# Top-32 attention: key projections woven with the score rounds of each batch's first unit

## The chip, the core and the metric

The kernel runs on one core of a Trainium2 chip as one launch. The metric is the device time of that launch in microseconds. The core has five engines that each take their own list of instructions in order and meet only at semaphores: TensorE (PE in the profile; PEld is its weight loads), VectorE (DVE), ScalarE (ACT), GpSimd (POOL) and SyncE (SP, which here issues the loads).

## What is computed

The reference is a chain of six layers over `x` of 4 x 256 x 256, with a context `ctx_768` of 4 x 4096 x 192. The change lies in the first layer alone, in the part that attends to the context and keeps the 32 largest scores of each row (4 batches, 4 heads of 32 columns, 256 queries, 4096 keys):

```python
Q = (x_text @ Wq).reshape(Bb, Tt, H, DH)
K = (x_vision @ Wk).reshape(Bb, Gg, H, DH)
scores = jnp.einsum('bthd,bghd->bhtg', Q, K) / np.sqrt(DH).astype(np.float32)
scores = jnp.where(vision_mask[:, None, None, :], scores, -jnp.inf)
topv, topi = jax.lax.top_k(scores, K_TOP)
probs = jax.nn.softmax(topv, axis=-1)
...
attn = jnp.zeros_like(scores).at[bi, hi, ti, topi].set(probs)
attn_mean = attn.mean(axis=1)
V = x_vision @ Wv
c_t = jnp.einsum('btg,bgd->btd', attn_mean, V)
```

`x_text` is the layer norm of `x`, `x_vision` the context. What follows (FiLM, a state-space convolution, an MLP, a self-attention, an FFN, a second attention to the context, a latent attention, a mixture of experts) is the same in both kernels.

## The kernel before

`program` (L3385) runs stages one after the other, each a block that all engines leave together. `topk_attention_stage` (L279) is the third of them. It has 16 units; a unit is one batch, 128 queries and two heads (`x` = 0, 1), so four units in a row (FH = 4) share a batch and its keys.

The work of a unit, engine by engine:

- **Key rounds**, `keys(b, n)`, n = 0 to 3, once per batch. TensorE (L399) projects four pieces of 256 context columns from a ring of four (`ctxc`, refilled by SP, L362) into one half of `work`, the PSUM tile of two halves; ScalarE (L685) copies that half into `kT`. A round covers 1024 keys.
- **Score rounds**, `scores(u, n)`, n = 0 to 7, for every unit. TensorE (L414) makes the scores of 512 keys for both heads in one half of `work`, two matmuls for the mask (L426) and two for the product (L429), each on 32 rows of the array. ScalarE's `fetch` (L691) copies them into the slot `s` of the unit. A key round n holds the keys of score rounds 2n and 2n+1.
- **Candidates and threshold** on VectorE: `candidates` (L510) takes the 8 largest of each 128 scores (L516), first all 32 pieces of head 0 and then of head 1; `threshold` (L520) finds the 32nd largest of these; `counts` and `check` prove it. Between two units of one batch VectorE takes the candidates of the next unit's head 0 in the gaps of this unit's threshold (`weave`, L650). At the last unit of a batch it doesn't.
- **Exponentials** on ScalarE, `exponentials(u, x, halves)` (L721): once the threshold of a head is known, a chain of small steps gives the shift (`shifts`, L702), then each half of the head's row is exponentiated into `e` (L729).
- **Masks** on VectorE, `mask` (L599, the instruction at L604): eight per unit, each a quarter of a head's row. The two quarters of a half wait for the exponential of that half. VectorE goes on to the next unit only after the eighth.
- **Sums** on POOL (L384, L386), and `attend` on TensorE (L433), which transposes the sums and multiplies them with the context; ScalarE copies between them (`turned`, `gathered`, `context_turned`).

Rounds of keys and scores share the two halves of `work` and one count, `r`: round r uses half r % 2, TensorE may start it when ScalarE has copied round r - 2 (`w_free`), and `key_round` and `round_of` (L337, L340) give the numbers. Before, the four key rounds of a batch come first and the 32 score rounds of its four units after them.

The order of each engine is written out by hand, in the loops over `w` (L476 on TensorE, L754 on ScalarE): while unit w is thresholded and masked, the scores of unit w + 1 are made. At the last unit of a batch (w % FH == FH - 1) the next batch's queries and keys come in between. ScalarE's order there:

```python
queries(w // FH + 1)
keys(w // FH + 1, 0)
gathered(g)
keys(w // FH + 1, 1)
context_turned(g)
exponentials(w, 0)
for n in range(2, KR):
    keys(w // FH + 1, n)
fetch(w + 1, range(2))
exponentials(w, 1, [0])
fetch(w + 1, range(2, 6))
exponentials(w, 1, [1])
fetch(w + 1, range(6, SC))
```

Of the kernel before, what the change touches and what calls it, by code (L numbers as in the profile page):

```python
# [269 lines left out]
FH, FD = 4, 32  # L270
# [8 lines left out]
def topk_attention_stage(nc, m, a, ccT):  # L279
# [8 lines left out]
    with Stage(nc, "topk") as st:  # L288
# [5 lines left out]
        SC, KR = KC_N, KC_N // 2  # L294
# [40 lines left out]
        cc_ready, cT_ready, cT_done = st.sem("cc_ready"), st.sem("cT_ready"), st.sem("cT_done")  # L335

        def key_round(b, n):  # L337
            return b * (KR + FH * SC) + n

        def round_of(u, n):  # L340
            return u // FH * (KR + FH * SC) + KR + u % FH * SC + n

        def e_half(u, x, half):
# [11 lines left out]
        with nc.Block() as block:  # L355
# [34 lines left out]
            def _(pe):  # L390
                def project_queries(b):
                    if b:
                        pe.wait_ge(q_done, b)
                    for c in range(DC):
                        ins = nc.tensor.matmul(small[:, T:2 * T], wq[:, c, :], m.xnT[:, c, b * T:(b + 1) * T],
                                               start=(c == 0), stop=(c == DC - 1))
                    ins.then_inc(q_ready, 1)
# [16 lines left out]
                def scores(u, rounds):  # L414
                    b, q, p = u // FH, u // 2 % TPB, u % 2
                    for n in rounds:
                        r = round_of(u, n)
                        if u % FH == 0 and n == 0:
                            pe.wait_ge(w_free, r)
                            pe.wait_ge(q_done, b + 1)  # L420
                            pe.wait_ge(picked, b + 1)
                        else:
                            pe.wait_ge(w_free, r - 1)
                        for x in range(2):
                            h = H4[2 * p + x]
                            nc.tensor.matmul(work[:, r % 2, x, :], pick[h, n, :], hide[h, :], start=True, stop=False)  # L426
                        for x in range(2):
                            h = H4[2 * p + x]
                            ins = nc.tensor.matmul(work[:, r % 2, x, :], qT[h, q * P:(q + 1) * P],  # L429
                                                   kT[h, n * BANK:(n + 1) * BANK], start=False, stop=True)  # L430
                        ins.then_inc(w_ready, 1)
# [37 lines left out]

                pe.wait_ge(landed, 3 * 16)  # L470
                project_queries(0)
                for n in range(KR):
                    keys(0, n)
                pe.wait_ge(ready, 6)
                scores(0, range(SC))
                for w in range(UNITS):  # L476
                    g = w // 2 - 1
                    if w + 1 == UNITS:
                        turn_context(g)
                    elif w % FH == FH - 1:  # L480
                        project_queries(w // FH + 1)
                        for n in range(KR):
                            keys(w // FH + 1, n)
                            if n == 1:
                                turn_context(g)
                        scores(w + 1, range(SC))
                    elif w % 2:
                        scores(w + 1, range(3))
                        if g >= 0:
                            turn_context(g)  # L490
                        scores(w + 1, range(3, SC))
                    elif w == 0:
                        scores(w + 1, range(SC))
                    else:
                        scores(w + 1, range(4))
                        attend(g, [0, 1, 2])
                        scores(w + 1, range(4, 6))
                        attend(g, [3, 4])
                        scores(w + 1, range(6, SC))
                        attend(g, range(5, TU + 1))  # L500
# [179 lines left out]
            def _(act):  # L680
                def queries(b):
                    act.wait_ge(q_ready, b + 1)
                    nc.scalar.mul(qT[:], small[:, T:2 * T], FD ** -0.5).then_inc(q_done, 1)
# [63 lines left out]

                nc.scalar.preload_act_table_set("natural_log_exp_and_others")
                queries(0)
                for n in range(KR):  # L750
                    keys(0, n)
                act.wait_ge(ready, 6)
                fetch(0, range(SC))
                for w in range(UNITS):  # L754
                    g = w // 2 - 1
                    if w + 1 == UNITS:
# [4 lines left out]
                    elif w % FH == FH - 1:  # L761
                        queries(w // FH + 1)
                        keys(w // FH + 1, 0)
                        gathered(g)
                        keys(w // FH + 1, 1)
                        context_turned(g)
                        exponentials(w, 0)
                        for n in range(2, KR):
                            keys(w // FH + 1, n)
                        fetch(w + 1, range(2))  # L770
                        exponentials(w, 1, [0])
                        fetch(w + 1, range(2, 6))
                        exponentials(w, 1, [1])
                        fetch(w + 1, range(6, SC))
                    elif w % 2:
                        fetch(w + 1, range(1))
                        if g >= 0:
# [2770 lines left out]
```

## Time and profile before

| | us |
|---|---|
| median of 3 runs | 2971.61 |
| lowest and highest | 2967.3, 2972.8 |
| the profiled execution | 2968.29 |
| its span in the trace | 2966.1 |

Over the span PE is busy 84% (2483.4 us), DVE 53%, ACT 39%, POOL 29%. These shares are of the whole program; the stage that is changed lies between 21.2 and 617.6 us, and there the shares are others: its own stretches have to be read. In the profile a time is counted from the span's start; PEclk is the clock that was granted to TensorE, 1.00 for 2.4 GHz and 0.50 for 1.2 GHz. A batch change is the passage from the last unit of a batch to the first of the next; there are three.

### The profile page before, as it was taken

What the parts mean: (1) busy time and instruction counts of PE and PEld (TensorE: products, weight loads), DVE (VectorE), ACT (ScalarE), POOL (GpSimd) and SP (SyncE); (2) the same over time, 40 slices, a digit from 0 to 9 for tenths busy, and PEclk for the clock granted to TensorE, in tenths of its full rate; (3) what the DMA queues carried; (4) which work ended last, traced back from release to release, by engine and by line L of the source; (5) the groups of instructions that cost most, each with busy time, mean ns of one, the idle gap of its engine ahead of it and who ended that gap; (6) DMA issues with size and microseconds to landing.
All of it is one profiled execution on the core that took longest, in us unless ns stands there. A gap on an engine that the chain in (4) does not pass through costs nothing. (4 is left out here: it accounts for less than half of the span.)

```text
span 2966.1 us, 59257 instructions
## 1 busy us (share of the span) xinstructions
PE 2483.4 (84%) x24588; PEld 1684.5 (57%) x24588; DVE 1566.1 (53%) x3390; ACT 1164.0 (39%) x1455; POOL 862.0 (29%) x485
## 2 busy tenths in 40 slices
PE   6686867476877878799999999999995889988398
PEld 3254544243445655467776766776754477777276
DVE  3989898977443541344444444444514444543532
ACT  3565656524254245244333443334433133332111
POOL 0334343301000000166565565656670100000000
PEclk8587777677787989999999999999996899999599
DMA  3012111010210000200100100100002000000452
GB/s 116 1 33 56 53 56 51 1 48 1 70 41 1 2 2 20 60 1 2 44 2 2 44 1 2 27 18 1 1 1 88 0 3 3 3 3 3 172 213 100
DMA packets 63300, 99.69 MB, mean 34 GB/s; under 512 B 8055, under 2 KB 48778, under 8 KB 58684
## 3 DMA queue, kind: packets, MB, share of 16 engines
q1 hardware_dynamic: 62844, 95.76, 10.4%
q8 instruction: 199, 3.26, 0.5%
q14 instruction: 65, 0.53, 0.1%
q0 software_dynamic: 192, 0.13, 0.0%
HBM read 94.76 MB, written 1.05 MB: 32 GB/s over the span
## 5 line engine op out<-in xcount | busy, mean ns | idle before, releaser
L2029 POOL TENSOR_TENSOR ctx_total<-ctx_total,ctx_pT 128x1024 f32<-128x1024 f32 x240 | 565.0, 2354 | 349.8 <-ACT ctx_pT L2236 348.0
L2236 ACT ACTIVATE ctx_pT<-ctx_work 128x1024 f32<-128x1024 f32 x256 | 262.2, 1024 | 543.0 <-PE ctx_work L2076 537.1
L2196 DVE TENSOR_REDUCE ctx_tops<-ctx_sc 128x1 f32<-128x512 f32 x512 | 329.3, 685 | 272.6 <-PE ctx_sc L2117 268.1
L2048 PE MATMUL ctx_acc<-ctx_pT,ctx_v 128*64 128x256 f32 x2048 | 277.5, 392 | 1.2 <-DVE ctx_o_all L2184 1.1
L2076 PE MATMUL ctx_work<-ctx_qT,ctx_kT 64*128 64x256 f32 x2048 | 264.4, 378 | 0.0
L516 DVE MAX8 keep_xn<-topk_s 128x8 f32<-128x128 f32 x1024 | 226.4, 278 | 29.0 <-ACT topk_s L700 28.3
L2076 PEld LDWEIGHTS ctx_work<-ctx_qT,ctx_kT 64*128 64x128 f32 x2048 | 197.0, 189 | 34.1
L2104 PEld LDWEIGHTS ctx_proj<-ctx_wv,ctx_ctxR 64*128 64x128 f32 x3072 | 191.1, 189 | 19.6 <-DVE ctx_v L2208 13.0
L2104 PE MATMUL ctx_proj<-ctx_wv,ctx_ctxR 64*128 64x128 f32 x3072 | 195.5, 274 | 7.0 <-DVE ctx_v L2208 4.8
L2090 PE MATMUL ctx_proj<-ctx_ctxR,ctx_wk 64*128 64x256 f32 x1536 | 192.2, 384 | 3.8 <-ACT ctx_kTb L2242 2.9
L429 PE MATMUL topk_work<-topk_kT,topk_qT 32*128 32x512 f32 x512 | 195.3, 856 | 0.0
L386 POOL TENSOR_TENSOR topk_s<-topk_s 128x1024 f32<-128x1024 f32 x60 | 141.8, 2378 | 167.7 <-DVE topk_s L604 165.5
L2048 PEld LDWEIGHTS ctx_acc<-ctx_pT,ctx_v 128*64 128x64 f32 x2048 | 124.2, 136 | 114.2 <-issue 61.1
L2208 DVE COPY ctx_v<-ctx_proj 128x1024 f32<-128x1024 f32 x64 | 78.2, 1222 | 207.5 <-PE ctx_proj L2104 207.5
L604 DVE SCALAR_TENSOR_TENSOR topk_s<-topk_s,keep_xn,topk_e 128x1024 f32<-128x1024 f32 x128 | 155.0, 1279 | 35.1 <-ACT topk_e L729 19.6
L2090 PEld LDWEIGHTS ctx_proj<-ctx_ctxR,ctx_wk 64*128 64x128 f32 x1536 | 147.9, 190 | 28.4 <-ACT ctx_kTb L2242 7.2
L426 PE MATMUL topk_work<-topk_hide,topk_pick 32*128 32x512 bf16 x256 | 66.6, 514 | 110.4 <-ACT topk_s L700 104.4
L700 ACT COPY topk_s<-topk_work 128x1024 f32<-128x1024 f32 x128 | 125.1, 1010 | 83.0 <-PE topk_work L429 44.2
L729 ACT ACTIVATE topk_e<-topk_s,topk_shift 128x2048 f32<-128x2048 f32 x64 | 126.4, 1999 | 15.1 <-DVE topk_s L604 14.0
L426 PEld LDWEIGHTS topk_work<-topk_hide,topk_pick 32*128 32x128 bf16 x256 | 14.0, 104 | 193.6 <-ACT topk_s L700 180.6
L384 POOL TENSOR_TENSOR topk_s<-topk_s 128x1024 f32<-128x1024 f32 x28 | 65.9, 2354 | 175.8 <-DVE topk_s L604 175.8
L453 PE MATMUL topk_acc<-topk_ctx,keep_xn 128*128 128x192 f32 x512 | 106.9, 360 | 11.4 <-ACT keep_xn L737 11.4
(557 smaller groups left out, 4251.8 us busy)
## 6 DMA issues: line engine op xcount, KB each, us to landing
moe_w<-in_moe_w_dram SPq DMA_DIRECT2D x32, 1024.0 KB, 7.5
topk_ctxc<-in_ctxT_dram SPq DMA_DIRECT2D x64, 192.0 KB, 3.0
topk_ctx<-in_ctx_dram SPq DMA_DIRECT2D x4, 3072.0 KB, 13.8
ctx_ctxR<-in_ctxT_dram SPq DMA_DIRECT2D x64, 192.0 KB, 3.7
film_mlp_w<-in_L_xattn_W_dram SPq DMA_DIRECT2D x2, 1024.0 KB
branches_vw<-in_lat_ws_dram SPq DMA_DIRECT2D x1, 1536.0 KB, 6.7
branches_v<-in_lat_ww_dram SPq DMA_DIRECT2D x1, 1536.0 KB, 14.1
keep_x<-in_x_dram SPq DMA_DIRECT2D x1, 1024.0 KB, 5.3
```

The lines of the kernel that those rows point to most:

```text
L386: nc.gpsimd.tensor_tensor(sa, sa, slot(u, 1)[:, quarter(c)], ALU.add).then_inc(added, 1)
L429: ins = nc.tensor.matmul(work[:, r % 2, x, :], qT[h, q * P:(q + 1) * P], kT[h, n * BANK:(n + 1) * BANK], start=False, stop=True)
L516: ins = v.max(cand[:, x, 8 * c:8 * c + 8], slot(u, x)[:, c * W:(c + 1) * W])
L604: v.scalar_tensor_tensor(out=sx, in0=sx, scalar=top[:, u % 2, x, K_TOP - 1:K_TOP], in1=e_quarter(u, x, c), op0=ALU.is_ge, op1=ALU.mult).th ...
L729: nc.scalar.activation(e_half(u, x, half), slot(u, x)[:, half * HALF:(half + 1) * HALF], ACT.Exp, bias=shift[:]).then_inc(e_ready, 1)
L2029: ins = nc.gpsimd.tensor_tensor(sums, sums, p, ALU.add)
L2048: ins = nc.tensor.matmul(acc[H2[e], 0:T], v[:, slot, g, e * CD:(e + 1) * CD], pT[:, s % PS, e, j, :], start=(g == 0), stop=(g == KT_N - 1))
L2076: ins = nc.tensor.matmul(work[:, e, j * T:(j + 1) * T], kT[H2[e], slot, g * P:(g + 1) * P], qT[H2[e], slot, :], start=False, stop=(j == 1))
L2090: ins = nc.tensor.matmul(proj[:, x, cols], wk[H2[x], k, pair * P:(pair + 1) * P], ctxR[H2[x], c, k, cols], start=(k == 0), stop=(k == CK - 1))
L2104: ins = nc.tensor.matmul(proj[:, x, cols], ctxR[H2[x], s // 2, k, cols], wv[H2[x], k, pair * P:(pair + 1) * P], start=(k == 0), stop=(k == ...
L2196: nc.vector.tensor_reduce(tops[:, k, w // TPB:w // TPB + 1], sc[:, (2 * w + e) % 3, :], X, ALU.max).then_inc(max_free, 1)
L2236: nc.scalar.activation(pT[:, s % PS].rearrange("p e j t -> p e (j t)"), work[:], ACT.Exp).then_inc(p_ready, 1)
```

## The change

The four key rounds of a batch no longer stand ahead of its score rounds. In the first unit of a batch each key round is followed by the two score rounds that need its keys: k0, s0, s1, k1, s2, s3, k2, s4, s5, k3, s6, s7. The other three units of a batch are as before. The numbers of rounds follow (`key_round` is 3n, `round_of` of a first unit 3(n // 2) + 1 + n % 2), and with them every wait on `w_ready` and `w_free`. An even score round of a first unit now waits until the key round just ahead of it has been copied. At the start, the wait for the masks and the pick table (`ready`) is moved ahead of the first key round on TensorE and on ScalarE. At a batch change ScalarE's order is written anew. VectorE, POOL and SP run the same instructions in the same order.

```diff
         def key_round(b, n):
-            return b * (KR + FH * SC) + n
+            return b * (KR + FH * SC) + 3 * n
 
         def round_of(u, n):
+            if u % FH == 0:
+                return u // FH * (KR + FH * SC) + 3 * (n // 2) + 1 + n % 2
             return u // FH * (KR + FH * SC) + KR + u % FH * SC + n
...
                         else:
-                            pe.wait_ge(w_free, r - 1)
+                            pe.wait_ge(w_free, r if u % FH == 0 and n % 2 == 0 else r - 1)
...
                 project_queries(0)
+                pe.wait_ge(ready, 6)
                 for n in range(KR):
                     keys(0, n)
-                pe.wait_ge(ready, 6)
-                scores(0, range(SC))
+                    scores(0, range(2 * n, 2 * n + 2))
...
                             keys(w // FH + 1, n)
                             if n == 1:
                                 turn_context(g)
-                        scores(w + 1, range(SC))
+                            scores(w + 1, range(2 * n, 2 * n + 2))
...
                 queries(0)
+                act.wait_ge(ready, 6)
                 for n in range(KR):
                     keys(0, n)
-                act.wait_ge(ready, 6)
-                fetch(0, range(SC))
+                    fetch(0, range(2 * n, 2 * n + 2))
...
                         queries(w // FH + 1)
                         keys(w // FH + 1, 0)
                         gathered(g)
+                        fetch(w + 1, range(2))
                         keys(w // FH + 1, 1)
                         context_turned(g)
                         exponentials(w, 0)
-                        for n in range(2, KR):
-                            keys(w // FH + 1, n)
-                        fetch(w + 1, range(2))
+                        fetch(w + 1, range(2, 4))
+                        keys(w // FH + 1, 2)
+                        fetch(w + 1, range(4, 6))
                         exponentials(w, 1, [0])
-                        fetch(w + 1, range(2, 6))
+                        keys(w // FH + 1, 3)
+                        fetch(w + 1, range(6, SC))
                         exponentials(w, 1, [1])
-                        fetch(w + 1, range(6, SC))
```

ScalarE at a batch change, from the exponentials of head 0 to the second half of head 1, in the kernel before (`topk_kT` is a key round's copy, `topk_s` a score round's, `topk_e` an exponential; a number behind x counts equal rows):

```order
L729 ACTIVATE topk_e<-topk_s,topk_shift 128x2048 x2
L688 COPY topk_kT<-topk_work 128x1024 x2
L700 COPY topk_s<-topk_work 128x2x512 x2
L715 ACTIVATE topk_etop,topk_den<-keep_xn,topk_ntop 128x32
L717 ACTIVATE topk_lden<-topk_den 128x1
L718 ACTIVATE topk_shift<-topk_lden,topk_ntop 128x1
L729 ACTIVATE topk_e<-topk_s,topk_shift 128x2048
L700 COPY topk_s<-topk_work 128x2x512 x4
L729 ACTIVATE topk_e<-topk_s,topk_shift 128x2048
L700 COPY topk_s<-topk_work 128x2x512 x4
```

The last exponential has two key copies and six score copies between itself and head 0, and the copies behind it are the last two scores of this unit and the first two of the next. The same place in the changed kernel (its lines stand two lower):

```order
L731 ACTIVATE topk_e<-topk_s,topk_shift 128x2048 x2
L702 COPY topk_s<-topk_work 128x2x512 x2
L690 COPY topk_kT<-topk_work 128x1024
L702 COPY topk_s<-topk_work 128x2x512 x2
L717 ACTIVATE topk_etop,topk_den<-keep_xn,topk_ntop 128x32
L719 ACTIVATE topk_lden<-topk_den 128x1
L720 ACTIVATE topk_shift<-topk_lden,topk_ntop 128x1
L731 ACTIVATE topk_e<-topk_s,topk_shift 128x2048
L690 COPY topk_kT<-topk_work 128x1024
L702 COPY topk_s<-topk_work 128x2x512 x2
L731 ACTIVATE topk_e<-topk_s,topk_shift 128x2048
L702 COPY topk_s<-topk_work 128x2x512 x2
```

All eight score copies of the first unit now stand ahead of the last exponential, and a key copy stands in each of the two stretches behind head 0.

TensorE at a batch change, in the kernel before (`topk_small` is the queries and, at L467, the context turned for the output; L407 is a key round, 8 matmuls each; L426 and L429 make a score round):

```order
L395 MATMUL topk_small<-keep_xnT,topk_wq 128x256 x2
L407 MATMUL topk_work<-topk_ctxc,topk_wk 128x256 x16
L467 MATMUL topk_small<-keep_ident,keep_xn 96x128 x2
L407 MATMUL topk_work<-topk_ctxc,topk_wk 128x256 x16
L426 MATMUL topk_work<-topk_hide,topk_pick 128x512 x2
L429 MATMUL topk_work<-topk_kT,topk_qT 128x512 x2
```

And in the changed kernel:

```order
L397 MATMUL topk_small<-keep_xnT,topk_wq 128x256 x2
L409 MATMUL topk_work<-topk_ctxc,topk_wk 128x256 x8
L428 MATMUL topk_work<-topk_hide,topk_pick 128x512 x2
L431 MATMUL topk_work<-topk_kT,topk_qT 128x512 x2
L428 MATMUL topk_work<-topk_hide,topk_pick 128x512 x2
L431 MATMUL topk_work<-topk_kT,topk_qT 128x512 x2
L409 MATMUL topk_work<-topk_ctxc,topk_wk 128x256 x8
L469 MATMUL topk_small<-keep_ident,keep_xn 96x128 x2
L428 MATMUL topk_work<-topk_hide,topk_pick 128x512 x2
L431 MATMUL topk_work<-topk_kT,topk_qT 128x512 x2
```

Two score rounds stand behind each key round, at the start of the stage in the same way.

## Rows read from the trace of the kernel before

**Rows 1.** Stretch, length; busy us of PE, PEld, DVE, ACT, POOL; PEclk; DMA share, GB/s.

```profile
63.40:596.50 533.10, 379.06 (x1602) 222.45 (x1598) 486.28 (x1731) 312.19 (x397) 206.73 (x88) 0.73 0.12 35
```

**Rows 2.** DVE's waits in the stage: waited for, us in total, times, longest.

```profile
DVE keep_xn L516 <- ACT topk_s L700: 28.3, 8, 20.2
DVE topk_s L604 <- ACT topk_e L729: 19.6, 7, 5.9
```

**Rows 3.** Timeline of the start: start, duration, engine, line, tiles, idle time before.

```profile
25.93 5.67 PEld L407 LDWEIGHTS topk_work<-topk_ctxc,topk_wk 96*128 96x128 f32 x16 [0.63 <-DMA topk_ctxc<-in_ctxT_dram]
27.45 0.69 DVE L620 COPY topk_pick<-topk_marks 128x1024 bf16<-128x1024 bf16 x1
32.13 1.01 ACT L688 COPY topk_kT<-topk_work 128x1024 f32<-128x1024 f32 x1 [5.68 <-PEq L412]
...
61.35 1.01 ACT L700 COPY topk_s<-topk_work 128x1024 f32<-128x1024 f32 x1 [1.12 <-PE topk_work L429]
```

**Rows 4.** Timeline of the first batch change, PE and ACT.

```profile
157.12 3.43 PEld L407 LDWEIGHTS topk_work<-topk_ctxc,topk_wk 96*128 96x128 f32 x16
161.08 1.01 ACT L688 COPY topk_kT<-topk_work 128x1024 f32<-128x1024 f32 x1 [3.16 <-PEq L412]
...
165.29 1.01 ACT L688 COPY topk_kT<-topk_work 128x1024 f32<-128x1024 f32 x1 [2.88 <-PEq L412]
...
166.47 0.33 ACT L715 ACTIVATE topk_etop<-keep_xn,topk_ntop 128x32 f32<-128x32 f32 x1
...
171.28 0.99 ACT L688 COPY topk_kT<-topk_work 128x1024 f32<-128x1024 f32 x1
173.84 1.01 ACT L688 COPY topk_kT<-topk_work 128x1024 f32<-128x1024 f32 x1 [1.57 <-PEq L412]
174.91 0.39 PE L426 MATMUL topk_work<-topk_hide,topk_pick 32*128 32x512 bf16 x2 [1.20 <-ACT topk_kT L688]
...
176.26 2.09 ACT L700 COPY topk_s<-topk_work 128x1024 f32<-128x1024 f32 x2 [1.41 <-PE topk_work L429]
178.24 0.32 ACT L715 ACTIVATE topk_etop<-keep_xn,topk_ntop 128x32 f32<-128x32 f32 x1
...
181.16 1.91 ACT L700 COPY topk_s<-topk_work 128x1024 f32<-128x1024 f32 x2
...
187.67 2.00 ACT L729 ACTIVATE topk_e<-topk_s,topk_shift 128x2048 f32<-128x2048 f32 x1
```

**Rows 5.** Timeline of the first batch change, DVE.

```profile
178.21 7.26 DVE L604 SCALAR_TENSOR_TENSOR topk_s<-topk_s,keep_xn,topk_e 128x1024 f32<-128x1024 f32 x6 [1.07 <-issue]
189.70 2.48 DVE L604 SCALAR_TENSOR_TENSOR topk_s<-topk_s,keep_xn,topk_e 128x1024 f32<-128x1024 f32 x2 [4.23 <-ACT topk_e L729]
```

**Rows 6.** The other two batch changes: first key copy and last two masks.

```profile
297.37 1.01 ACT L688 COPY topk_kT<-topk_work 128x1024 f32<-128x1024 f32 x1 [3.16 <-PEq L412]
...
326.81 2.48 DVE L604 SCALAR_TENSOR_TENSOR topk_s<-topk_s,keep_xn,topk_e 128x1024 f32<-128x1024 f32 x2 [5.94 <-ACT topk_e L729]
...
436.51 1.01 ACT L688 COPY topk_kT<-topk_work 128x1024 f32<-128x1024 f32 x1 [3.16 <-PEq L412]
...
465.43 2.48 DVE L604 SCALAR_TENSOR_TENSOR topk_s<-topk_s,keep_xn,topk_e 128x1024 f32<-128x1024 f32 x2 [5.94 <-ACT topk_e L729]
```

**Rows 7.** The same view as rows 1 for two stretches of 2 us.

```profile
50.00:52.00 2.00, 2.00 (x8) 0.85 (x6) 0.74 (x4) 1.01 (x1) 0.00 (x0) 0.50 1.11 326
176.00:178.00 2.00, 1.90 (x12) 0.91 (x10) 1.03 (x6) 1.68 (x2) 0.00 (x0) 0.87 0.00 0
```

**Rows 8.** A score pair at the low clock: PE's start, ACT's copies.

```profile
182.21 0.60 PE L426 MATMUL topk_work<-topk_hide,topk_pick 32*128 32x512 bf16 x2 [0.56 <-ACT topk_s L700]
...
186.76 1.01 ACT L700 COPY topk_s<-topk_work 128x1024 f32<-128x1024 f32 x1 [1.12 <-PE topk_work L429]
```

**Rows 9.** Key matmuls by line, first those of 24 to 30.7 us, then 32 to 45.

```profile
L407 PE MATMUL topk_work<-topk_ctxc,topk_wk 96*128 96x256 f32 x11 | 5.0, 642 | 0.0
...
L407 PE MATMUL topk_work<-topk_ctxc,topk_wk 96*128 96x256 f32 x48 | 11.7, 391 | 1.0 <-DMA topk_ctxc<-in_ctxT_dram 0.5 <-PE topk_work L407 0.3
```

## The prediction

> **What bounds the kernel now.** I read the busy times of the stage's own stretch first, then the waits of VectorE, then the timelines of the start and of the three batch changes, engine by engine. Between 63.4 and 596.5 us VectorE is busy 486.28 of 533.10 us, PE 379.06 and ScalarE 312.19 [rows 1]: inside the stage VectorE sets the pace, whatever the shares of the whole program say. Its waits for another engine are few [rows 2]. It waits 28.3 us for score copies, all at the start: the first scores come late, and then each of the eight rounds of unit 0 is awaited. It waits 19.6 us for exponentials, nearly all at the three batch changes, where the last two masks of a batch wait 4.23, 5.94 and 5.94 us [rows 5, 6]. So only two places can move the end: the last score copy of unit 0, which ends at 61.35 + 1.01 = 62.36 [rows 3], and, at each batch change, the second exponential of head 1, which releases the last two masks; in the first change they end at 189.70 + 2.48 = 192.18 [rows 5]. Behind both VectorE runs on without a wait, and the next stage begins only when all engines have left this one, so that a shift of either goes through to the end.
>
> **The prices at 2.4 GHz**, all from the first batch change [rows 4, 5]. A key round takes 161.08 - 157.12 = 3.96 us from PE's start to the start of its copy. From a copy's start to PE's next round, which waited for it, are 174.91 - 173.84 = 1.07 us; from PE's start of a score round to its copy 176.26 - 174.91 = 1.35. Two score copies occupy ScalarE 178.24 - 176.26 = 1.98. From the second key copy to the start of head 0's exponentials (with the small context copy between) are 166.47 - 165.29 = 1.18, and these take 171.28 - 166.47 = 4.81. The first half of head 1 with its shift takes 181.16 - 178.24 = 2.92. From the start of the last exponential to the masks are 189.70 - 187.67 = 2.03.
>
> **The start.** The change puts a wait on PE ahead of the first key round: the pick table is made at 27.45 + 0.69 = 28.14, while the first key round began at 25.93 [rows 3]. PE, the key copies behind it and the loads that refill the ring all move by 28.2 - 25.93 = 2.27; the first key copy moves from 32.13 to 34.40. Then come three cycles of copy, score pair and key round: 1.07 + 1.35 + 1.07 + 3.96 = 7.45 each, so the last key copy starts at 56.75, its first score copy 2.42 later at 59.17, and the pair, 2.09 long [rows 4], ends at 61.26. Against 62.36 that is -1.1 us. VectorE gets its first scores already behind the copy at 36.8, but its list is unchanged: head 0 of unit 0 through all eight rounds before anything of head 1. Only the last round counts, and the earlier start buys idle time.
>
> **A batch change.** Before, TensorE did key rounds 2 and 3 while ScalarE was busy with head 0's exponentials. Now key round 2 writes a half of `work` that score round 2 still holds, and that copy stands behind those exponentials. So the cover is gone and the work stands in one line. From the first key copy at 161.08: score copy 163.50, key round 1 at 164.57, its copy 168.53, exponentials 169.71, score copy 174.52, key round 2 at 175.59, its copy 179.55, score copy 181.97. From there ScalarE does the pair and the first half of head 1, to 181.97 + 1.98 + 2.92 = 186.87, and PE key round 3 beside it, to 181.97 + 1.07 + 3.96 = 187.00. Then its copy, score copy 189.42, last exponential 191.40, masks 193.43 to 195.91. That is 34.83 us from the first key copy, against 31.10 before: +3.7. The other two changes took 326.81 + 2.48 - 297.37 = 31.92 and 465.43 + 2.48 - 436.51 = 31.40 [rows 6], so +2.9 and +3.4. The score copies that now come ahead of the last exponential cost VectorE nothing more, as it needs them only behind its masks. POOL's sums wait for the masks and shift with them. SP's ring is refilled while the score pairs run, which hides the short waits for pieces inside a key round. Together the three give +10.1, with the start +9.0, if TensorE stays at 2.4 GHz.
>
> **The clock.** It won't stay there. At 174.91, behind four key rounds, score rounds begin, and within 176 to 178 us the mean is 0.87, so the clock fell to 1.2 GHz at about 177.5, 2.6 us after the first score matmul [rows 4, 7]. It fell likewise at all four places where score rounds follow key rounds, twice sooner and once later. Score rounds alone then keep it at 0.50, though PE is busy 2.00 of 2.00 us [rows 7]. In the woven order every key round follows such a pair. A key round that begins at 1.2 GHz has its price in the first round of the stage: 32.13 - 25.93 = 6.20 us, +2.24 over 3.96, with 11 of its 16 matmuls slow (642 ns against 391) [rows 3, 9]; with all 16 slow, 2.24 x 16/11 = 3.26. I take 2.75, between the two. A score pair at 1.2 GHz takes 186.76 + 1.01 - 182.21 = 5.56 to the end of its copies [rows 8], against 176.26 + 2.09 - 174.91 = 3.44: +2.1.
>
> How many are slow? At a batch change key round 2 is for sure: PE idles from about 172, when its pair is done, to 175.6. Key rounds 1 and 3 come right behind a pair; I take two in three, as the fall came in two or three of the four places within a pair's length. That is 2.33 x 2.75 = 6.4, and half a pair, 1.1, for the scores still made at the low clock: 7.5 per batch change, 22.5 for three. At the start, three key rounds at two in three and half a pair: 5.5 + 1.1 = 6.6. In all +29.1.
>
> **The sum** is 9.0 + 29.1 = +38 on the profiled execution of 2968.3 (span 2966.1 and 2.2 around it): 3006. The median stands 3.3 above that execution, so 2971.6 + 38 = 3010.
>
> **The rivals.**
> (1) The clock stays at 2.4 GHz, because each key round comes in time to hold it. Then only the +9.0 is left: 2980.6. For it: from 32 to 45 us, in key rounds alone, their matmuls took the short 391 ns throughout [rows 9]. Against it: the fall within a pair, and the idle time behind head 0's exponentials, which no key round fills. The Trainium skill, TensorE: Matmul & The Clock Gate, section "Part 1: The HAM clock gate", ties the clock to how busy PE has recently been; by that rule PE, which is hardly idle at the start, would keep its clock there. The trace disagrees for these rounds: 2.00 of 2.00 busy at 0.50 [rows 7].
> (2) Not slower: TensorE still gets key round 2 done behind head 0's exponentials. That takes 3.96 from each change, 11.9 in all, and 9.0 - 11.9 = -2.9 gives 2968.7. It decides at 171.6: key round 2 must start by then, not at 175.6, and the clock must hold as well. Against it is the wait itself, on the copy that ScalarE has placed behind the exponentials.
> (3) The low clock covers nearly everything: all twelve key rounds behind a pair at 3.26 (39.1) and two slow pairs in each of the four stretches (17): 9.0 + 56 = +65, 3037.
> (4) VectorE swallows the shift later in the stage. Its waits behind a batch change are near nothing [rows 2], so there is no slack: about 2972.
>
> **How the numbers follow.** The forecast, falls at most pairs, has 0.80; (3) 0.08; (1) 0.06; (2) 0.04; (4) 0.02. The low end is +9.0 and one slow key round of 2.24 per batch change, +15.7: 2987. The high end goes most of the way to (3): 3030. A measurement of this kernel can tell about 0.2%, 5.9 us, from no change. Slower by more than that are the forecast, (1) and (3), less a little for (1) near the edge: 0.93; within it 0.05, from (2) and (4); faster 0.02, the better part of (2).
>
> **What would show it.** In the changed profile: the first score copy near 37 us and the last of unit 0 at 61 or later; in each batch change key round 2 starting only behind the copy that follows head 0's exponentials; VectorE waiting before the first mask pair of head 1 as well as before the last, some 10 us more per change; PEclk swinging between its levels from one key round to the next, and key matmuls at about 640 ns where most had 391 or less. Wrong would be: a last mask within 32 us of the first key copy, or PEclk 1.00 throughout.

## The result, and the profile after

The changed kernel takes 2999.36 us (median of 4 runs, 2992.81 to 3013.44) against 2969.45 (2962.39 to 2972.8) for the kernel before: ratio 1.011, interval 1.0068 to 1.0153, so about 30 us slower. The forecast was 3010 (2987 to 3030). The profiled execution of the changed kernel is the slowest of its four, 3013.44 with a span of 3011.2; against that of before the span grew by 45.1.

Line numbers are two higher than before. First the stage's own stretch and VectorE's waits in it, as in [rows 1, 2] (stretch, length; busy us of PE, PEld, DVE, ACT, POOL; PEclk; DMA share, GB/s; then waited for: us in total, times, longest):

```profile
63.40:645.40 582.00, 393.85 (x1633) 240.57 (x1631) 488.16 (x1739) 316.75 (x400) 206.65 (x88) 0.72 0.12 36
```

```profile
DVE topk_s L606 <- ACT topk_e L731: 63.9, 12, 12.1
DVE keep_xn L518 <- ACT topk_s L702: 37.1, 8, 10.6
```

VectorE has the work it had (488 us against 486), in a stretch 49 us longer. Its waits for exponentials grew from 19.6 to 63.9, those for score copies from 28.3 to 37.1. Together that is 53 us, the whole loss and a little more.

The start, against [rows 3]: ScalarE's copies, then PE's rows between them (start, duration, engine, line; idle time before and what ended it in brackets).

```profile
35.06 1.01 ACT L690 COPY topk_kT<-topk_work 128x1024 f32<-128x1024 f32 x1 [8.56 <-PEq L414]
37.42 1.01 ACT L702 COPY topk_s<-topk_work 128x1024 f32<-128x1024 f32 x1 [1.35 <-PE topk_work L431]
...
45.56 1.01 ACT L690 COPY topk_kT<-topk_work 128x1024 f32<-128x1024 f32 x1 [5.47 <-PEq L414]
...
66.56 1.01 ACT L690 COPY topk_kT<-topk_work 128x1024 f32<-128x1024 f32 x1 [4.96 <-PEq L414]
68.93 2.09 ACT L702 COPY topk_s<-topk_work 128x1024 f32<-128x1024 f32 x2 [1.35 <-PE topk_work L431]
```

```profile
36.35 1.02 PE L431 MATMUL topk_work<-topk_kT,topk_qT 32*128 32x512 f32 x4
...
37.43 1.60 PE L431 MATMUL topk_work<-topk_kT,topk_qT 32*128 32x512 f32 x4
38.96 6.47 PE L409 MATMUL topk_work<-topk_ctxc,topk_wk 96*128 96x256 f32 x16
46.63 0.39 PE L428 MATMUL topk_work<-topk_hide,topk_pick 32*128 32x512 bf16 x2 [1.20 <-ACT topk_kT L690]
...
60.47 5.96 PE L409 MATMUL topk_work<-topk_ctxc,topk_wk 96*128 96x256 f32 x16
```

The key copies are 10.50 us apart in all three cycles, (66.56 - 35.06) / 3. The last score copy of unit 0 ends at 71.02, not 62.36: +8.66. Key rounds 1 to 3 keep PE for 6.47, 6.22 and 5.96 us, and the second score round of a pair is already slow (1.60 against 1.02). The clock falls inside the pair and comes back inside the key round:

```profile
36.00:38.00 2.00, 1.87 (x12) 0.87 (x12) 0.00 (x0) 0.65 (x2) 0.00 (x0) 0.93 0.29 98
38.00:40.00 2.00, 2.00 (x7) 0.86 (x4) 0.87 (x4) 1.36 (x2) 0.00 (x0) 0.50 0.00 0
...
46.00:48.00 2.00, 1.37 (x10) 0.74 (x12) 0.00 (x0) 0.65 (x2) 0.00 (x0) 0.99 0.52 179
```

From 34 to 70 us the key matmuls took 568 ns in the mean, where those of 32 to 45 us took 391 [rows 9]:

```profile
L409 PE MATMUL topk_work<-topk_ctxc,topk_wk 96*128 96x256 f32 x52 | 20.2, 568 | 0.0
```

The first batch change, against [rows 4, 5]: ScalarE, then PE's key round 2, then VectorE's last masks.

```profile
184.03 3.89 ACT L731 ACTIVATE topk_e<-topk_s,topk_shift 128x2048 f32<-128x2048 f32 x2
187.83 1.90 ACT L702 COPY topk_s<-topk_work 128x1024 f32<-128x1024 f32 x2
195.60 1.01 ACT L690 COPY topk_kT<-topk_work 128x1024 f32<-128x1024 f32 x1 [5.88 <-PEq L414]
...
201.71 2.00 ACT L731 ACTIVATE topk_e<-topk_s,topk_shift 128x2048 f32<-128x2048 f32 x1
206.10 1.01 ACT L690 COPY topk_kT<-topk_work 128x1024 f32<-128x1024 f32 x1 [2.39 <-PEq L414]
...
211.45 2.00 ACT L731 ACTIVATE topk_e<-topk_s,topk_shift 128x2048 f32<-128x2048 f32 x1
```

```profile
188.87 6.61 PE L409 MATMUL topk_work<-topk_ctxc,topk_wk 96*128 96x256 f32 x16 [3.64 <-ACT topk_s L702]
```

```profile
203.74 2.48 DVE L606 SCALAR_TENSOR_TENSOR topk_s<-topk_s,keep_xn,topk_e 128x1024 f32<-128x1024 f32 x2 [12.02 <-ACT topk_e L731]
213.49 2.48 DVE L606 SCALAR_TENSOR_TENSOR topk_s<-topk_s,keep_xn,topk_e 128x1024 f32<-128x1024 f32 x2 [7.27 <-ACT topk_e L731]
```

Key round 2 starts only when score copy 2 is made, behind head 0's exponentials, and is slow. The last exponential stands behind it and behind key round 3. From the first key copy at 171.34 to the end of the last mask are 44.63 us; 44.70 and 44.96 in the other two changes, against 31.10, 31.92 and 31.40 before [rows 5, 6]: +39.87. With the start's 8.66 that is 48.5. VectorE begins the next stage at 666.08 us, not at 617.62, also +48.5, so all of it reached the end of the stage. The span grew by 45.1 only: what follows is the same in both kernels and took 2345 us in this execution against 2348, within the 2342 to 2352 that it takes over all the traces.

### The profile page after: what moved, and what is told of

It reads as the page before. It is cut to its first block and busy times, and to the rows that moved or that the text cites. A ratio compares the mean times of both kernels' runs of the same rounds, so it can differ in the third digit from the quotient of the medians.

```text
span 3011.2 us, 59258 instructions
## 1 busy us (share of the span) xinstructions
PE 2480.3 (82%) x24588; PEld 1693.4 (56%) x24588; DVE 1566.3 (52%) x3390; ACT 1164.3 (39%) x1455; POOL 860.7 (29%) x485
## 3 DMA queue, kind: packets, MB, share of 16 engines
q8 instruction: 199, 3.26, 0.5%
HBM read 94.76 MB, written 1.05 MB: 32 GB/s over the span
## 5 line engine op out<-in xcount | busy, mean ns | idle before, releaser
L518 DVE MAX8 keep_xn<-topk_s 128x8 f32<-128x128 f32 x1024 | 226.4, 278 | 37.8 <-ACT topk_s L702 37.1
L2107 PEld LDWEIGHTS ctx_proj<-ctx_wv,ctx_ctxR 64*128 64x128 f32 x3072 | 191.1, 189 | 19.6 <-DVE ctx_v L2211 13.1
L606 DVE SCALAR_TENSOR_TENSOR topk_s<-topk_s,keep_xn,topk_e 128x1024 f32<-128x1024 f32 x128 | 155.1, 1279 | 75.2 <-ACT topk_e L731 63.9
L431 PE MATMUL topk_work<-topk_kT,topk_qT 32*128 32x512 f32 x512 | 175.6, 779 | 0.0
L428 PE MATMUL topk_work<-topk_hide,topk_pick 32*128 32x512 bf16 x256 | 59.8, 463 | 138.5 <-ACT topk_s L702 120.1
```

Source lines behind the costliest of these rows:

```text
L518: ins = v.max(cand[:, x, 8 * c:8 * c + 8], slot(u, x)[:, c * W:(c + 1) * W])
L606: v.scalar_tensor_tensor(out=sx, in0=sx, scalar=top[:, u % 2, x, K_TOP - 1:K_TOP], in1=e_quarter(u, x, c), op0=ALU.is_ge, op1=ALU.mult).th ...
L2107: ins = nc.tensor.matmul(proj[:, x, cols], ctxR[H2[x], s // 2, k, cols], wv[H2[x], k, pair * P:(pair + 1) * P], start=(k == 0), stop=(k == ...
```

## The experiments

In all of them "last masks" is the time from the first key copy of a change to the end of the last mask, at the three changes in order, in the profiled execution. Medians and ratios are against the kernel before in the same group of runs (2966.4, 2966.5 and 2966.1).

**The start alone, the changes alone.** `key_round`, `round_of` and the even rounds' wait follow a `woven(b)`: `b == 0` in the first run, `b > 0` in the second; the loops of the part that isn't woven are those of before.

```diff
-            return b * (KR + FH * SC) + 3 * n
+            return b * (KR + FH * SC) + (3 * n if woven(b) else n)
```

> The changed kernel, but only the start of the stage (batch 0) woven; the three batch changes stand as in the kernel before. The kernel before: 2969.5 us; the changed one: 2999.4. Theory (the woven order makes its key rounds run at 1.2 GHz): key round copies about 10.5 us apart where 7.45 would do at 2.4 GHz, last score copy of unit 0 at 68 to 71 us against 62.4, so +6 to +9: 2975 to 2979, a bit over a fifth of the whole loss. Rival A (the moved wait and the order alone, clock held): last score copy at 61.3, 2968.5. Rival B (VectorE swallows what comes late at the start): late copies in the trace, yet 2969.5. VectorE's wait for score copies should be 37 us (28.3 before) by the theory and 27 by rival A; its wait for exponentials stays near 19.6 us.

> The changed kernel, but only the three batch changes woven; the start has its four key rounds first and the wait for the pick table behind them, as before. Theory (order and clock both cost, per change +3.4 for the lost cover behind head 0's exponentials and 7 to 10 for slow key rounds): last masks of a batch end 40 to 45 us from the first key copy (31.1 to 31.9 before), +22 to +40 in all, 2991 to 3009, most of the whole loss. Rival A (order alone at 2.4 GHz): 34.8 us from the first key copy, +10, 2979.5. Rival B (most of the loss is the start): within 5 us of the kernel before, 2969 to 2975. VectorE's wait for exponentials is 60 us or so by the theory, 30 by rival A, 20 by rival B; its wait for score copies stays at 28.

Start alone: 2969.1 (2953.6 to 2987.1), ratio 1.0015 (0.9988 to 1.0041): under the theory's 2975 to 2979 and where both rivals stand, but the interval holds all three. The rows of its profiled execution, 2977.1, are the theory's: copies 10.50 apart, VectorE's wait for score copies 38.4, and unit 0's last score copy ending at 72.80, later still than 68 to 71:

```profile
71.79 1.01 ACT L705 COPY topk_s<-topk_work 128x1024 f32<-128x1024 f32 x1 [1.07 <-PE topk_work L434]
```

Changes alone: 3000.5, ratio 1.0107 (1.007 to 1.0145), last masks 41.45, 44.65, 41.74. Most of the loss sits at the changes; its rivals A and B are out.

```profile
DVE topk_s L609 <- ACT topk_e L734: 56.5, 11, 10.1
DVE keep_xn L521 <- ACT topk_s L705: 28.5, 8, 19.8
```

**ScalarE's order.** The exponentials of head 1 come as early as their inputs allow.

```diff
                         keys(w // FH + 1, 2)
-                        fetch(w + 1, range(4, 6))
                         exponentials(w, 1, [0])
+                        fetch(w + 1, range(4, 6))
+                        exponentials(w, 1, [1])
                         keys(w // FH + 1, 3)
                         fetch(w + 1, range(6, SC))
-                        exponentials(w, 1, [1])
```

> The changed kernel with ScalarE's order at the batch change written again: behind key copy 2 first half 0 of head 1's exponentials, then score copies 4 and 5, then half 1, and only then key copy 3 and score copies 6 and 7. Nothing on TensorE moves. Theory (the last masks wait for an exponential that stands behind two slow key rounds and four score copies): with key round 3 still slow but no longer ahead of the last exponential, the last masks end some 8 to 10 us sooner at each change, and score copies 6 and 7 still come in time for VectorE, which needs them only about 6.5 us behind its masks: 24 to 30 us off, 2970 to 2976. Rival A (score copies 6 and 7 take the place of the exponential as VectorE's last wait): the waits for exponentials shrink, those for score copies grow by as much, 2990 to 3000. Rival B (the masks wait mainly for key round 2 and its score pair): first pair of head 1's masks still late, 10 off at most, 2989.

2979.6, ratio 1.0044 (1.0027 to 1.0062): 20 of the 30 us back, a little less than expected; last masks 32.37, 34.83, 34.40. Score copies 6 and 7 were not waited for at the changes, so rival A is out. Rival B's wait is what is left: the first pair of head 1 still waits 5.85 for an exponential behind key copy 2.

```profile
192.62 2.48 DVE L606 SCALAR_TENSOR_TENSOR topk_s<-topk_s,keep_xn,topk_e 128x1024 f32<-128x1024 f32 x2 [5.85 <-ACT topk_e L731]
196.33 2.48 DVE L606 SCALAR_TENSOR_TENSOR topk_s<-topk_s,keep_xn,topk_e 128x1024 f32<-128x1024 f32 x2 [1.23 <-ACT topk_e L731]
```

**The clock held.** Filler, matmuls whose result nobody reads, in the places where TensorE waits; at the start too, two behind each key round.

```diff
+                def fill(k):
+                    for _ in range(k):
+                        nc.tensor.matmul(turn[:, 0, 0:2 * P], m.ident[:], m.xnT[:, 0, 0:2 * P], start=True, stop=True)
...
                             keys(w // FH + 1, n)
+                            fill(1 if n == 1 else 2)
...
                             scores(w + 1, range(2 * n, 2 * n + 2))
+                            if n == 1:
+                                fill(6)
```

> The changed kernel with dense filler on TensorE, which nobody reads and which computes nothing of the reference: two fp32 matmuls of 128 rows and 256 columns behind each woven key round while its copy is made (one behind key round 1 of a batch change), and six behind score pair 2, 3 of a batch change, where TensorE waits for head 0's exponentials. No wait and no order changes. Theory (the loss over the +9.0 of the order is the clock): with 2.4 GHz held, key rounds take 4 us from PE's start to their copy, the last masks end about 35 us from the first key copy, and the start ends near 62: 2978 to 2982. Rival A (the key rounds are slow for another reason, such as the loads of the ring or the weights): they still take 7 us, 2999 or more. Rival B (the filler is too little to hold the clock everywhere): some key rounds at 4 and some at 7 us, 2983 to 2995.

2973.0, ratio 1.0021 (1.0006 to 1.0037), under the theory's 2978 to 2982. PEclk is 1.00 from 36 to 60 us, PE's key rounds behind a score pair take 3.72 us, copies are 7.28 apart, unit 0's last score copy ends at 61.00, and the last masks are 34.50, 34.50, 34.79. So the key rounds were slow by the clock, not by their loads (rival A).

```profile
36.00:60.00 24.00, 23.38 (x110) 14.19 (x108) 5.24 (x24) 10.14 (x11) 0.00 (x0) 1.00 0.61 184
```

```profile
41.99 1.01 ACT L698 COPY topk_kT<-topk_work 128x1024 f32<-128x1024 f32 x1 [2.83 <-PEq L414]
...
49.27 1.01 ACT L698 COPY topk_kT<-topk_work 128x1024 f32<-128x1024 f32 x1 [2.83 <-PEq L414]
...
58.91 2.09 ACT L710 COPY topk_s<-topk_work 128x1024 f32<-128x1024 f32 x2 [1.35 <-PE topk_work L435]
```

```profile
191.72 2.48 DVE L614 SCALAR_TENSOR_TENSOR topk_s<-topk_s,keep_xn,topk_e 128x1024 f32<-128x1024 f32 x2 [3.84 <-ACT topk_e L739]
```

**Filler in the kernel before.**

```diff
                 pe.wait_ge(ready, 6)
+                fill(2)
                 scores(0, range(SC))
...
-                        scores(w + 1, range(SC))
+                        fill(2)
+                        scores(w + 1, range(4))
+                        fill(4)
+                        scores(w + 1, range(4, SC))
```

> The kernel before with the same kind of filler on TensorE (read by nobody, computing nothing of the reference): two matmuls ahead of the first score round at the start; at each batch change two ahead of score round 0 and four ahead of score round 4. It tells what the filler is worth by itself, without the woven order. Theory (in the kernel before the low clock touches only score rounds, which cost little): a few score rounds at 1.3 us instead of 2.13, 1 to 3 us off at the start and 0 to 2 per batch change, 2958 to 2966 against 2966.4. Rival A (filler by itself gives the kernel as much as it gave the woven order, 26 us): 2940 to 2950. Rival B (it only takes PE's time): 2967 to 2970.

2952.9, ratio 0.995 (0.9933 to 0.9967): 14 us off, more than the theory, half of rival A's 26. Two matmuls (1.10 us) in the 1.24 us in which PE waits for the last key copy keep 2.4 GHz through all eight score rounds of unit 0:

```profile
44.77 1.10 PE L416 MATMUL topk_turn<-keep_xnT,keep_ident 128*128 128x256 f32 x4
45.82 0.39 PE L430 MATMUL topk_work<-topk_hide,topk_pick 32*128 32x512 bf16 x2
```

```profile
48.00:60.00 12.00, 11.73 (x62) 3.99 (x60) 9.46 (x43) 10.30 (x11) 0.00 (x0) 1.00 0.72 190
62.00:68.00 6.00, 0.84 (x6) 0.37 (x6) 5.86 (x31) 5.90 (x8) 0.00 (x0) 0.68 0.00 0
```

The kernel before, without filler, waits and then has this in the same stretch:

```profile
45.89 0.39 PE L426 MATMUL topk_work<-topk_hide,topk_pick 32*128 32x512 bf16 x2 [1.24 <-ACT topk_kT L688]
```

```profile
48.00:60.00 12.00, 12.00 (x36) 4.98 (x36) 5.24 (x24) 6.10 (x7) 0.00 (x0) 0.50 0.72 193
```

So the same score rounds ran for 12 us at either level, and what differs ahead of them is whether the gap was filled; with filler the clock next fell where PE waits for ScalarE (62 to 68 us). Last masks 29.97, 29.96, 30.35, which is 4 us off over the three changes; with 6 at the start that is 10 of the 14, and where the rest came from stays open. With filler in both, though not at the same places, the woven order costs 2973.0 - 2952.9 = 20, not 9: the order before loses to the clock too.

**Gap or kind of work.** The woven kernel with filler, its matmuls on 32 rows instead of 128.

```diff
-                        nc.tensor.matmul(turn[:, 0, 0:2 * P], m.ident[:], m.xnT[:, 0, 0:2 * P], start=True, stop=True)
+                        nc.tensor.matmul(turn[:, 0, 0:2 * P], m.ident[0:32, :], m.xnT[0:32, 0, 0:2 * P], start=True, stop=True)
```

> The changed kernel with filler at the same places and of the same number and columns as in the run with dense filler (2973.0), but each matmul uses 32 rows of the array, as the score rounds do, not 128. Read by nobody. It asks whether the clock falls because TensorE waits in its gaps, or because of the kind of work. Theory A (kind of work: score-like matmuls don't hold 2.4 GHz however busy PE is): key rounds at 7 us again, 2990 to 3010. Theory B (the gaps, in which TensorE waits for the key copy): key rounds at 4 us, last masks at 34.5 from the first key copy, 2970 to 2977. Between the two, 2977 to 2990, the rows of the granted clock decide.

2982.2, ratio 1.0062 (1.0044 to 1.0081): between the two, so the rows decide. Of the nine key rounds behind a short gap (three at the start, 1 and 3 of each change) eight are fast, copies 7.28 to 7.34 apart; with dense filler all nine were; without filler 23 of 30 such rounds were slow (start of the changed kernel, of the start alone, and of both woven runs with another ScalarE order: 7 of 12; key round 1: 10 of 12; key round 3 of the changed kernel and of the changes alone: 6 of 6). There the gap decides, not the kind of work. Behind head 0's exponentials this filler doesn't hold the clock: key round 2 was slow in all three changes (6.66 us in the first), and with dense filler in none. PE waited 1.22 us there, against 0.89 with dense filler; whether that or the kind of work made the difference stays open.

```profile
166.97 1.01 ACT L698 COPY topk_kT<-topk_work 128x1024 f32<-128x1024 f32 x1 [2.83 <-PEq L414]
180.95 1.01 ACT L698 COPY topk_kT<-topk_work 128x1024 f32<-128x1024 f32 x1 [5.92 <-PEq L414]
188.28 1.01 ACT L698 COPY topk_kT<-topk_work 128x1024 f32<-128x1024 f32 x1
```

**The cover restored.** With filler (2, 1, 5 and 2 behind the key rounds, 2 behind score pair 2, 3), and then without:

```diff
                         context_turned(g)
-                        exponentials(w, 0)
                         fetch(w + 1, range(2, 4))
+                        exponentials(w, 0)
                         keys(w // FH + 1, 2)
-                        fetch(w + 1, range(4, 6))
                         exponentials(w, 1, [0])
+                        fetch(w + 1, range(4, 6))
+                        exponentials(w, 1, [1])
                         keys(w // FH + 1, 3)
                         fetch(w + 1, range(6, SC))
-                        exponentials(w, 1, [1])
```

> The changed kernel with filler (as in the kernel that had it, two, one, five and two behind the four key rounds of a change and two behind score pair 2, 3) and with ScalarE's order at the batch change written so that key round 2 has its cover again: score copies 2 and 3 stand ahead of head 0's exponentials, then key copy 2, half 0 of head 1, score copies 4 and 5, half 1, key copy 3, score copies 6 and 7. Theory (the order's own cost of +9.0 was the cover lost behind head 0's exponentials and the two key copies ahead of the last one): with the clock held the last masks end 27 to 28 us from the first key copy (31 to 32 before), 2950 to 2956. Rival A (key round 2's wait is not what held them): 33 us or more, 2966 to 2975. Rival B (head 0's exponentials, 2 to 4 us later, hold up VectorE's first masks): 29 to 31 us, 2958 to 2966.

> The changed kernel without filler, with ScalarE's order at the batch change in which score copies 2 and 3 stand ahead of head 0's exponentials and the last exponential ahead of key copy 3 (2950.1 with filler). Theory (the order gives back the lost cover, and three slow key rounds at each change and at the start cost what they did): last masks 30 to 32 us from the first key copy, as in the kernel before, and 4 to 9 lost at the start: 2968 to 2976. Rival A (with the cover restored slow key rounds don't matter at all): 2950 to 2958. Rival B (the slow key rounds alone cost as much as before): 2985 or more.

With filler 2950.1, ratio 0.9936 (0.9914 to 0.9958), last masks 26.67, 27.07, 26.67: as expected. Without, 2964.9, ratio 1.0003 (0.9988 to 1.0019): no different from the kernel before, 3 us under the theory's range and 7 above rival A's; last masks 30.73 at each change, although key round 1 is slow in all three:

```profile
159.38 1.01 ACT L690 COPY topk_kT<-topk_work 128x1024 f32<-128x1024 f32 x1 [3.16 <-PEq L414]
169.88 1.01 ACT L690 COPY topk_kT<-topk_work 128x1024 f32<-128x1024 f32 x1 [5.76 <-PEq L414]
179.09 0.99 ACT L690 COPY topk_kT<-topk_work 128x1024 f32<-128x1024 f32 x1
```

Apart from score copies 2 and 3, which now stand ahead of head 0's exponentials, this order is that of the run with ScalarE's other order; the cover alone is worth the step from 1.0044 to 1.0003. Key round 2 no longer waits for the end of these exponentials. It ran at 2.4 GHz in all three changes and was done about 2 us before they ended:

```profile
173.37 3.72 PE L409 MATMUL topk_work<-topk_ctxc,topk_wk 96*128 96x256 f32 x16
```

Key round 1 stands ahead of all exponentials, and its slow clock still costs: the last masks come 4.1 us later than with filler at the first change, and 3.2 of these are there at key copy 1 (10.50 behind key copy 0 against 7.33). Key round 3, slow too, stands behind the last exponential; behind it VectorE waits 1.06 and 1.05 us for a score copy at two of the changes.

The start of this run, without any filler, kept 2.4 GHz; the same stretch of the changed kernel, whose start is the same, stands below it:

```profile
36.00:60.00 24.00, 20.24 (x98) 12.25 (x96) 5.49 (x26) 10.45 (x11) 0.00 (x0) 1.00 0.61 186
```

```profile
36.00:60.00 24.00, 21.48 (x68) 12.66 (x68) 3.88 (x18) 7.16 (x8) 0.00 (x0) 0.68 0.30 94
```

**Better than both.** The kernel before with the last exponential moved up:

```diff
                         exponentials(w, 1, [0])
-                        fetch(w + 1, range(2, 6))
+                        fetch(w + 1, range(2, 4))
                         exponentials(w, 1, [1])
-                        fetch(w + 1, range(6, SC))
+                        fetch(w + 1, range(4, SC))
```

> The kernel before with one line of ScalarE's order at the batch change changed: the last exponential (half 1 of head 1) stands behind score copies 2 and 3, no longer behind 4 and 5 too. Theory (the last two masks wait 4.2, 5.9 and 5.9 us for that exponential, and the score copies behind it are needed 5 us later at the earliest): these waits go, 16 us in all, 2950 to 2953 against 2966.4. Rival A (the late score copies become VectorE's next wait): the exponentials' waits shrink from 19.6 to 4, but score copies are waited for at the batch changes, 2960 to 2966. Rival B (no slack is turned into time later): within 3 us of the kernel before.

2955.8, ratio 0.9962 (0.9944 to 0.998): 11 us, two thirds of the 16. Last masks 26.78, 28.28, 29.59; score copies weren't waited for at the changes. In the third change the first pair of head 1 now waits for its exponential, behind a key copy 3 that came 14.51 us after the first (13.05 before):

```profile
450.91 2.48 DVE L604 SCALAR_TENSOR_TENSOR topk_s<-topk_s,keep_xn,topk_e 128x1024 f32<-128x1024 f32 x2 [3.07 <-ACT topk_e L729]
454.62 2.48 DVE L604 SCALAR_TENSOR_TENSOR topk_s<-topk_s,keep_xn,topk_e 128x1024 f32<-128x1024 f32 x2 [1.23 <-ACT topk_e L729]
```

To this, head 1's candidates beside head 0's in unit 0 (`ahead` is 23):

```diff
-                    candidates(u, 0, range(early, PARTS))
+                    if u == 0:
+                        for c in range(PARTS):
+                            candidates(0, 0, [c])
+                            if c < ahead:
+                                candidates(0, 1, [c])
+                    else:
+                        candidates(u, 0, range(early, PARTS))
...
-                    at = 0
+                    at = ahead if u == 0 else 0
```

> The kernel before with the earlier last exponential (as in the run sent with it) and one change on VectorE: in unit 0, whose scores come slower than VectorE reads them, it takes 23 of the 32 candidate pieces of head 1 as well, each right behind head 0's piece; the other nine stay between the steps of head 0's threshold. Theory (VectorE idles about 1 us in each of the eight rounds at the start): 23 x 0.2 = 4.5 us of work moves into that idle time, so 3.5 to 4.5 us under the kernel with the earlier exponential alone, 2945 to 2949. Rival A (the last round then lasts longer and the threshold chain has no work beside it): 0 to 1 us off, 2949 to 2953.

2952.7, ratio 0.9943 (0.9922 to 0.9965): 3 us under the one above, in rival A's range, and the intervals overlap, so not told apart. In the trace VectorE's wait for score copies falls from 27.9 to 23.3. Then these two with the filler of the kernel before, and the same with the best woven changes:

> The kernel before with three things that each gained: the earlier last exponential, head 1's candidates beside head 0's in unit 0, and the filler of dense matmuls (two ahead of score round 0 at the start; two and four ahead of score rounds 0 and 4 at a batch change). Theory (they act at different places: last masks 26.5 to 27 us from the first key copy, last score copy of unit 0 at 56 to 57 us instead of 62.4): 6 at the start from the clock, 3 to 4 from the candidates, 13 to 14 at the changes, 2940 to 2946 against 2966.5. Rival (at 1.2 us a round VectorE no longer idles at the start, so that the candidates gain nothing, and the changes were at their floor without filler): 2946 to 2951.

> The start of the kernel before (four key rounds first) with two filler matmuls ahead of its score rounds and head 1's candidates beside head 0's; the batch changes woven, with filler and ScalarE's order of the best woven run (2950.1). Theory (that run's changes were at VectorE's floor, 26.7 us from the first key copy, so that only the start is left): 4 to 8 under it, 2942 to 2946, no different from the unwoven kernel with the same three things. Rival (the woven changes free VectorE or ScalarE further on): 2 or more below that kernel.

2942.2, ratio 0.9923 (0.9906 to 0.994), and 2944.7, 0.9925 (0.9906 to 0.9943): 24 and 21 us under the kernel before, and weaving adds nothing. In the first, VectorE waits once at the start and then takes 55 pieces in a row:

```profile
49.00 10.73 DVE L524 MAX8 keep_xn<-topk_s 128x8 f32<-128x128 f32 x55 [21.06 <-ACT topk_s L715]
```

## Why the prediction came out, and where it missed

**What bounds the stage** held: VectorE's work is unchanged, and the loss is its waits at the two places named.

**The start at 2.4 GHz** (-1.1, last score copy at 61.26) held: 61.00 with the clock held, -1.4. The first key copy came at 35.06, not 34.40.

**A change at 2.4 GHz** (34.83 us, +10.1 for three) held to 0.4 us: 34.50, 34.50, 34.79, or +9.4. Key round 2 started behind the copy that follows head 0's exponentials, as worked out.

**The clock's size** was too small in the profiled execution: +29.1 was forecast. There it cost 39.87 - 9.37 = 30.5 at the changes (22.5) and 8.66 + 1.36 = 10.0 at the start (6.6). The step that failed is the count, "two in three" for key rounds 1 and 3: all twelve rounds were slow. The price of a round was near: 2.75, 2.50 and 2.24 over the 3.72 of a fast one at the start, 6.61 - 3.72 = 2.9 for key round 2 of the first change; 2.75 was taken. Half a slow pair per stretch was too little as well: the clock fell within nearly every pair, so that each lost part of its second round (0.6 us in the first, 1.60 against 1.02). So the stage lost 48.5 in that execution, where the sum said 38. The median rose by only 30, so that the forecast of 3010 stands between the traced execution, 3013.44, and the median, 2999.36. That it came within 11 us of the median is in part luck: the sum left out slow rounds that the traced execution had. The number of slow rounds differs between executions (three, three, one and none at the four starts without filler, 7 of 12), which would explain that; the changed kernel's three faster executions left no trace, so it is argued and not shown. Of the key rounds 1 and 3 that stood behind a short gap at a change, without filler, 16 of 18 were slow where two in three was taken.

**The clock's reason** was wrong. I held that a score pair brings the clock down and that score rounds keep it down, and set the row of 2.00 of 2.00 busy at 0.50 against the rule on how busy PE has been. That row shows only that the clock doesn't rise there. With the 1.24 us gap filled, the same score rounds held 1.00 for 12 us. The gap in which PE waits for the key copy is what lets it fall, though not each time (23 of 30 rounds, against none of nine with dense filler), and the woven order makes three such gaps per batch more. What decides between one execution and another stays open. The Trainium skill, TensorE: Matmul & The Clock Gate, section "Part 1: The HAM clock gate", ties the clock to how busy PE has recently been, and says that the ramp varies from run to run. The traces agree with the second (PEclk 1.00 and 0.68 for the same order and the same 1.20 us gaps at the start of two executions). With the first they agree in part: filling the gap held the clock, but in the kernel before it stayed at 0.50 from 48 to 60 us with PE busy 12.00 of 12.00.

**The rivals.** (1), the clock held, happened at the start of one execution without filler, and with filler throughout; its +9.0 was 6.2 there by the ratio. (2), key round 2 hidden, needed ScalarE's order: with head 1's exponentials moved up as well, the loss was gone once score copies 2 and 3 stood ahead of head 0's exponentials (1.0044, then 1.0003). (3) had all twelve rounds slow, as in the profiled execution, but at 3.26 each and with two slow pairs per stretch: +65 against +48.5. (4) is out: the next stage began 48.5 us later, as much as the start and the changes lost.

## What to carry to other kernels

Before weaving two kinds of rounds through one pair of buffers, follow the copies that free them in the copying engine's own order: a round that used to be made behind long work there can lose its cover, and each alternation adds a wait on TensorE that can cost its clock. What costs is what stands between the pacing engine and its releaser; moving an exponential ahead of copies that nobody needed yet was worth 11 us in the old order, and two of them 20 in the new one. A short gap filled with matmuls that nobody reads can be cheaper than the gap.

## What the runs showed that was not expected

Two matmuls of filler, 1.10 us, saved 6 us at the start of the kernel before (unit 0's last score copy ended at 56.4 instead of 62.4). And two executions of the same start, in the same order and with the same gaps, were granted 0.68 and 1.00 on average between 36 and 60 us, which is worth 9.7 us from the first key copy to the last score copy (35.96 against 26.28).
